# T tiles of 32 rows by 128 columns issued as two matmuls of 32 rows by 64 columns

## The diff under test

In the branch for T tiles, one matmul with 128 weight columns becomes a loop over two parts, each with 64 weight columns that write 64 partitions of the same PSUM bank. Both read the same rows of `xt`. Tiles of a block with itself stay as they are.

```diff
                         else:
                             s = TILES[2 * g + half][1]
-                            at = (FIRST_SLOT[kk] + 2 + i) * P
-                            last = nc.tensor.matmul(o, w_sb[s * D:(s + 1) * D, at:at + P], xt[s * D:(s + 1) * D, kk, :],
-                                                    start=True, stop=True)
+                            for part in range(2):
+                                cols = slice(part * P // 2, (part + 1) * P // 2)
+                                at = (FIRST_SLOT[kk] + 2 + i) * P + part * P // 2
+                                last = nc.tensor.matmul(o[cols, :], w_sb[s * D:(s + 1) * D, at:at + P // 2],
+                                                        xt[s * D:(s + 1) * D, kk, :], start=True, stop=True)
                     last.then_inc(t_made, 1)
```

## The computation

```python
e = jnp.stack([tbl_0[ids[:, 0]], tbl_1[ids[:, 1]], ..., tbl_39[ids[:, 39]]], axis=1)   # 512 x 40 x 32
z = jnp.einsum('bpd,pde,bpe->bp', e[:, iidx, :], bilinear_matrices, e[:, jidx, :])     # 512 x 780
h = jnp.concatenate([z, dense_ctx], axis=1)
h = jnp.maximum(h @ W_top1 + b_top1, 0.0)      # 796 -> 512
h = jnp.maximum(h @ W_top2 + b_top2, 0.0)      # 512 -> 256
y = h @ W_top3                                 # 256 -> 1
```

## Baseline

| What | Value |
|---|---|
| Median of 3 runs | 186.9 us (186.24 to 186.99) |
| Span of the profiled execution | 184.7 us |
| TensorE matmul busy | 172.5 us (93%) |
| TensorE weight load busy | 60.9 us (33%) |
| VectorE busy | 148.2 us (80%) |
| GpSimd busy | 106.9 us (58%) |
| ScalarE busy | 53.3 us (29%) |

### Its profile

One profiled execution on the slowest core, in us unless ns is written; L12 is line 12 of the kernel. 1 busy time (PEld: TensorE's weight loads), 2 busy tenths in 40 slices (PEclk: granted clock), 3 DMA queues, 4 the chain that ended last, 5 costly groups with the idle time before them and its releaser, 6 DMA issues.

```text
span 184.7 us, 4108 instructions
## 1 busy us (share of the span) xinstructions
PE 172.5 (93%) x1774; PEld 60.9 (33%) x1774; DVE 148.2 (80%) x147; ACT 53.3 (29%) x53; POOL 106.9 (58%) x114
## 2 busy tenths in 40 slices
PE   6778788989999999999799999999999999998994
PEld 6432332233332332322232233333323333331362
DVE  1899999999599898899969999798799986780500
ACT  3888496898100201112011111102110111101421
POOL 2687877878787777777778777777930022202000
PEclk9999999999999999999999999999999999999999
DMA  5996120441065970231010000000000000000000
GB/s 153 356 412 264 24 89 11 114 128 18 11 156 126 320 282 14 48 133 18 11 18 14 13 16 14 14 14 16 7 4 0 0 4 0 5 0 0 4 0 0
DMA packets 7786, 13.07 MB, mean 71 GB/s; under 512 B 2164, under 2 KB 4728, under 8 KB 7768
## 3 DMA queue, kind: packets, MB, share of 16 engines
q1 hardware_dynamic: 4552, 11.15, 17.8%
q0 software_dynamic: 3072, 1.58, 4.9%
q10 hardware_dynamic: 144, 0.08, 0.2%
HBM read 12.67 MB, written 0.00 MB: 69 GB/s over the span
## 4 chain that ended last, share of the span: by engine, by line
PE 48%; POOL 35%; issue 11%; DMA 4%; ACT 0%; DVE 0%
POOL emb L489 35%; PE ps_z L701 16%; PE ps_t L687 15%; PE ps_x L735 8%; PE ps_t L747 4%; DMA idx<-ids 3%; PE ps_t L721 2%; PE ps_t L681 1%; DMA emb<-tbl,idx 1%; PE ps_t L714 1%; PE ps_x L662 1%; PE ps_z L758 1%; ACT late_z L534 0%; DVE prod L617 0%
## 5 line engine op out<-in xcount | busy, mean ns | idle before, releaser
L603 DVE TENSOR_TENSOR prod<-ps_t,xt 128x1024 f32<-128x1024 f32 x100 | 116.7, 1218 | 16.6 <-PE ps_t L687 14.3
L489 POOL DMA_INDIRECT emb<-tbl,idx x96 | 95.8, 998 | 32.8 <-issue 29.0
L687 PE MATMUL ps_t<-xt,w_sb 32*128 32x512 f32 x360 | 54.3, 640 | 0.0
L701 PE MATMUL ps_z<-prod,ones 128*32 128x512 f32 x400 | 53.3, 605 | 0.0
L497 POOL TENSOR_TENSOR late_z<-late_z,tbl_oh 128x512 f32<-128x512 f32 x8 | 10.1, 1280 | 27.3 <-ACT tbl_oh L541 27.3
L687 PEld LDWEIGHTS ps_t<-xt,w_sb 32*128 32x128 f32 x360 | 16.6, 183 | 22.5 <-issue 14.2
L735 PE MATMUL ps_x<-late_z,late_w 128*32 128x256 f32 x320 | 22.2, 379 | 0.0
L563 DVE TENSOR_SCALAR hot_dve<-ids,ramp 128x2048 bf16<-128x2048 int16 x26 | 18.2, 748 | 3.7 <-DMA ids<-ids_oh 3.7
L701 PEld LDWEIGHTS ps_z<-prod,ones 128*32 128x32 f32 x400 | 7.9, 108 | 38.2 <-DVE prod L603 22.1
L512 ACT ACTIVATE hot_act<-ids,neg_ramp 128x2048 bf16<-128x2048 int16 x8 | 15.9, 1992 | 2.6 <-DMA ids<-ids_oh 2.6
L735 PEld LDWEIGHTS ps_x<-late_z,late_w 128*32 128x32 f32 x320 | 10.4, 110 | 18.4 <-issue 16.2
(11 more groups left out here) (65 smaller groups left out, 88.2 us busy)
## 6 DMA issues: line engine op xcount, KB each, us to landing
ids<-ids_oh SPq DMA_DIRECT2D x4, 512.0 KB, 6.9
emb<-tbl,idx POOLq DMA_INDIRECT x96, 2.3
late_w<-w SPq DMA_DIRECT2D x1, 1280.0 KB
tbl_oh<-small_tables SPq DMA_DIRECT2D x2, 512.0 KB, 7.1
w_sb<-w_pairs SPq DMA_DIRECT2D x1, 704.0 KB, 4.1
tbl_oh<-small_tables SPq DMA_DIRECT2D x1, 640.0 KB, 11.0
w_sb<-w_pairs SPq DMA_DIRECT2D x1, 640.0 KB
w_sb<-w_pairs SPq DMA_DIRECT2D x1, 576.0 KB, 4.6
```

What stands on the lines that cost most here:

```text
L489: nc.gpsimd.indirect_dma_start(emb[:, n % E_RING, t, u * D:(u + 1) * D], None, tables[field], bass.IndirectOffsetOnAxis(ap=idx[:, at:at + ...
L603: nc.vector.tensor_tensor(prod[:, g % PROD_RING, :].rearrange("p (i b) -> p i b", i=2), ps_t[PAIR[g]][:, :].rearrange("p (i b) -> p i b", ...
L687: last = nc.tensor.matmul(o, w_sb[s * D:(s + 1) * D, at:at + P], xt[s * D:(s + 1) * D, kk, :], start=True, stop=True)
L701: last = nc.tensor.matmul(ps_z[q * D:(q + 1) * D, :], ones[:, v * D:(v + 1) * D], prod[:, t // 2 % PROD_RING, t % 2 * B:(t % 2 + 1) * B], ...
```

## Timing with the edit

Change in run time: -0.42%.

The changed kernel takes 186.15 us (median of 17 runs, 185.86 to 186.43) and the kernel before 187.01 us in 17 runs beside it. The ratio is 0.9958, 95% interval 0.9948 to 0.9967: faster by 0.42%, which is 0.79 us, 0.62 to 0.97 by the interval. The two medians lie 0.86 us apart.

A forecast was written before the change was run, and what follows sets the result against it. The prediction took TensorE to bound the kernel after the last gather at about 91.9 us, VectorE close behind. Column savings and added records nearly cancel: +0.01 us a unit, 0.3 us over 24 units, giving 187.2 us, range 185.8 to 189.4.

The forecast's parts named there:

- the two terms: In each T unit, savings from narrower columns against the cost of more records: about even, taken as +0.01 us a unit.
- The term for the columns: In a T unit, two records in a row shorten by some 0.05 us with 64 columns in place of 128.
- The term for more tiles: In a T unit, eight more records at about 7 ns each cost 0.05 us.
- the unit that both terms were read from: Own-block unit, 32 records of 32 rows by 32 columns: next stage 1.15 us later, against 1.07 for a T unit.
- the straight line: Direct interpolation between the T unit and the own-block unit: +0.03 us a unit for 64 columns.
- where a saving counts: After the last gather lands at about 91.9 us, TensorE sets the end; each nanosecond of about 24 T units can count.
- the halves overlap: In a T unit, column groups within one row group overlap, so the two halves should not run one after the other.
- The rival in which both halves of a row group take turns: T units grow by about 1 us, 24 us in all, to 211 us; no own chance, slower overall 0.31.
- the milder form: Weight loads and issue add 0.1 us a T unit, giving 189.3 us; no own chance, slower overall 0.31.
- a gain partly lost to the multiplies: Two VectorE multiplies, 2.44 us, soon bound behind TensorE, so part of any gain would be lost; part not sized.

## Afterwards

### Why the prediction was wrong

A T unit is the four T tiles (eight after the change) of one field block with one earlier block, one or two per group of 32 rows. Its time runs from the start of its first record to the start of the next stage. Each tile has two records, a first and a second pass.

**Missed: the balance of the two terms.** The prediction said that narrower weights and more records would about cancel ("about even", +0.01 us a unit), 187.2 us in all, a little slower. A unit became 26 ns shorter, 1.071 to 1.045 us. The 25 units behind 92 us, where TensorE sets the end, sum to 0.63 us less, and by that the stretch to the end of the kernel shrank; the median went from 187.01 to 186.15 us. The term for the columns was right in size: 0.05 us was forecast, and the time between a tile's two passes fell from 534 to 480 ns. The term for more tiles was twice too large. It was taken as 7 ns for each of eight more records, 0.05 us. What counts is the number of tiles ahead of the last second pass: four more, at 6.7 ns each, 27 ns. The second records of the tiles add nothing of their own: from the last second pass to the next stage it is 517 ns with eight tiles as with four.

**Missed with it: the unit that both terms were read from.** The unit of a block's products with itself, with 16 tiles of 32 rows by 32 columns, took 1.15 us. The prediction shared out its extra time over 24 more records, and the straight line between it and the unit of four tiles gave +0.03 us. The record starts of that unit show a gap of 82 ns among its first passes, ahead of its second group, and more gaps further on. T tiles cut into 16 matmuls of the same shape, without such gaps, took 1.087 us a unit. So the end of the line was too high. That 7 ns a record comes near the measured 6.7 ns a tile is chance: 0.16 us over 24 records was in truth 12 more tiles, 80 ns at that step, and the gap. A line was also the wrong form: with 128, 64 and 32 columns the unit takes 1.071, 1.045 and 1.087 us, a minimum in the middle, because the saving on columns halves with each step (54, then 27 ns) while the number of tiles doubles.

**Main cause.** The kernel became faster because each T unit begins with a weight load that nothing covers, whose time goes with the columns of a tile: half of the columns take off 54 ns a unit, and four more tiles give back only 27. With half of the columns and no more tiles (the second half of each T tile left out in blocks 7 to 9), the unit fell to 1.017 us and the kernel to 185.35 us against 186.99; with the second half put back the unit is 1.045 us. So narrowing alone gains 54 ns a unit, and four more tiles cost 27 or 28 ns of that. That the term is the load itself is read from the traces. The load for a tile's second pass starts 108, 55 and 28 ns behind that for its first with 128, 64 and 32 columns, and the second pass about 426 ns later at each width. The load's own records shorten by the same 53 ns (183 to 130), and the 517 ns at the other end of a unit do not depend on the width at all. The Trainium skill, page TensorE: Matmul & The Clock Gate, section LDWEIGHTS (loading the stationary operand), has the time of a load go with the columns and not with the rows, at P / 1.2 ns; the trace agrees on the slope, 54 ns for 64 columns or 0.84 ns each, while whole load records are longer, 183 ns for 128 columns.

**Why it is uncovered.** In the trace before, stages with the same tile shape load ahead: the layer-1 loads start 0.43 us before their matmuls, under a burst with the same 128x32 tiles. At the T unit the shape changes, and its loads start only with its matmuls, also where they wait for nothing that the profile shows. With 64-column tiles in the first group of each unit and 128-column tiles in the second, the two groups ran one after the other, 2.07 us a unit, and the kernel took 227.17 us against 186.91. The Trainium skill, page TensorEngine Tiling (Array Packing), section Key Properties, says that "Mode switching requires drain"; this run agrees, with 1 us for each added switch. No run gave the T unit and its neighbours one shape, so what the load would cost if it were covered is not measured.

**Held: where a saving counts.** The prediction put the path that sets the end on TensorE behind a gather that lands at about 92 us, with 24 units there. Split only in blocks 7 to 9, the kernel took 186.29 us, ratio 0.9964 (0.9951 to 0.9978), the whole gain within the interval; split only in the blocks below, 187.05 us, ratio 1.0003 (0.999 to 1.0016). But that gather is not the last to land, as the prediction had it: GpSimd starts gathers until 129 us. It is the last that TensorE waited for in the traces before and after. The 0.63 us of the profiled executions lie at the lower end of the interval of the gain, 0.62 to 0.97 us; whether there is more to the gain, no run settles.

**Held: the halves overlap.** The rival in which both halves of a row group take turns, for 211 us, is out: eight tiles start 6.7 ns apart. So is the milder form, 0.1 us more a unit.

**Missed: a gain partly lost to the multiplies.** The prediction took two VectorE multiplies as 2.44 us, the sum of their records. But multiplies in a row start 1.13 us apart, so that their records overlap and a pair takes 2.26 us. Periods of a unit, a burst and a layer-1 step went from 2.50 to 2.47 us, and VectorE still sat idle for 0.11 us in each (0.14 before). With the second half of the tiles left out the period reached 2.445 us with 0.09 us idle, and even then all 24 units brought what they had saved. So nothing was lost.

### What to carry to other kernels

Where stages with different tile shapes alternate on TensorE, count what each switch leaves uncovered: a weight load by its columns, then one issue step per tile, and weigh the two for each width, since the best can lie between the extremes (here 64 columns of 32, 64 and 128). Give tiles that are to run together one shape: 32x64 and 32x128 did not overlap here. A stage's length is best read from the start of one stage to the start of the next and from the records' first and second passes, and a unit is only fit to interpolate from once one has looked for waits inside it.

### What was not expected of the hardware

Mixing two tile shapes in a unit, both with 32 rows and in separate groups of rows, cost 1 us a unit and 40 us in all. And 16 tiles in a unit do not start 6.7 ns apart all through: the last two start 15 and 17 ns after the one before, which put the last first pass at 118 ns rather than 100. Why is not shown.
